# Edge biases of a graph attention layer made with turned edges as weights, inside the slots' sums; other pauses and carriers in attention

**Profiler page.** One profiled execution on the slowest core, in us unless ns is written; L12 is line 12 of the kernel. 1 busy time (PEld: TensorE's weight loads), 2 busy tenths in 40 slices (PEclk: granted clock), 3 DMA queues, 4 the chain that ended last, 5 costly groups with the idle time before them and its releaser, 6 DMA issues. The chain is left out here.

```text
span 2457.2 us, 58004 instructions
## 1 busy us (share of the span) xinstructions
PE 1835.9 (75%) x14721; PEld 1493.3 (61%) x14722; DVE 1596.1 (65%) x4853; ACT 1564.1 (64%) x3672; POOL 1738.9 (71%) x1783
## 2 busy tenths in 40 slices
PE   8877777777777777776388888888887888878645
PEld 7855555555555555555266766666676666666533
DVE  9644444444444444445277888888888888888766
ACT  8777777777777777775256666666666666666415
POOL 8077777777777777777777777777777777777415
PEclk9988888888888888888567777776877678776557
DMA  5233333333333333331244444444444444444232
GB/s 201 72 92 94 93 93 93 93 93 93 93 93 93 93 93 93 93 91 44 71 112 108 110 111 109 110 111 110 111 111 110 111 111 110 111 110 111 63 101 84
DMA packets 161607, 245.59 MB, mean 100 GB/s; under 512 B 44647, under 2 KB 105003, under 8 KB 161289
## 3 DMA queue, kind: packets, MB, share of 16 engines
q0 software_dynamic: 70528, 133.75, 22.0%
q1 hardware_dynamic: 83914, 107.72, 15.3%
q10 hardware_dynamic: 7111, 3.47, 0.5%
HBM read 216.09 MB, written 28.70 MB: 100 GB/s over the span
## 5 line engine op out<-in xcount | busy, mean ns | idle before, releaser
L1087 POOL DMA_INDIRECT attend_kv<-kv_rows,attend_rec x880 | 843.1, 958 | 276.4 <-issue 271.2
L624 POOL DMA_INDIRECT sorted_records<-rank_record,rank_row x832 | 803.6, 966 | 281.3 <-issue 245.1
L1151 PE MATMUL attend_sum_ps<-attend_wv,attend_hot 128*128 128x136 f32 x1760 | 369.5, 391 | 82.4 <-ACT attend_piece L1260 57.4
L1151 PEld LDWEIGHTS attend_sum_ps<-attend_wv,attend_hot 128*128 128x128 f32 x1760 | 343.7, 288 | 97.1 <-issue 96.8
L1116 PE MATMUL attend_q_ps<-q,attend_hot_t 128*128 x2640 | 346.9, 255 | 74.2 <-DVE attend_prod L1311 66.2
L822 DVE TENSOR_TENSOR rank_before<-rank_same_ps,below 128x512 bf16<-128x512 f32 x208 | 134.0, 686 | 354.3 <-PE rank_same_ps L674 354.3
L1116 PEld LDWEIGHTS attend_q_ps<-q,attend_hot_t 128*128 128x128 bf16 x2640 | 255.2, 105 | 159.9 <-issue 94.9
L1236 ACT CAST attend_hot<-attend_hot_b 128x1024 f32<-128x1024 bf16 x110 | 222.2, 2020 | 93.2 <-DVE attend_hot_b L1368 92.4
L1311 DVE TENSOR_TENSOR attend_prod<-attend_q_ps,attend_kv 128x512 f32<-128x512 f32 x220 | 142.2, 688 | 206.7 <-DMA attend_kv<-kv_rows,attend_rec 206.7
L717 PE MATMUL rank_project_ps<-w_kvq,rank_x_t 128*128 128x256 f32 x100 | 60.5, 708 | 283.0 <-ACT rank_x_t L782 283.0
L758 ACT ACTIVATE rank_off<-iota_r,neg_lo 128x128 bf16<-128x128 bf16 x800 | 245.0, 394 | 0.0
(11 more groups left out here) (293 smaller groups left out, 4127.6 us busy)
## 6 DMA issues: line engine op xcount, KB each, us to landing
rank_edges<-in_edge_attr SPq DMA_DIRECT2D x103, 512.0 KB
rank_lo_rows<-lo_by_tile SPq DMA_DIRECT2D x104, 256.0 KB, 3.8
attend_kv<-kv_rows,attend_rec POOLq DMA_INDIRECT x880
sorted_records<-rank_record,rank_row POOLq DMA_INDIRECT x832, 2.1
sorted_records<-prepare_blank POOLq DMA_DIRECT2D x8, 888.0 KB, 12.0
attend_rec<-sorted_records SPq DMA_DIRECT2D x110, 64.0 KB
merge_rows<-prepare_zero POOLq DMA_DIRECT2D x2, 1800.0 KB, 24.3
kv_rows<-rank_kv_out SPq DMA_DIRECT2D x49, 64.0 KB
```

What stands on the lines that cost most here:

```text
L624: pool.indirect_dma_start(rec_dram[:, :], bass.IndirectOffsetOnAxis(ap=row[:, v, t:t + 1], axis=0), record[:, v, t, :], None).then_inc(sca ...
L1087: pool.indirect_dma_start(kv[:, v, t, :], None, kv_dram[:, :], bass.IndirectOffsetOnAxis(ap=rec[:, v, t, H + 2:H + 3], axis=0)).then_inc(k ...
L1151: mm = pe.matmul(sum_ps[:, bank, i * W:(i + 1) * W], hot[:, u, t, :], wv[:, v % 4, t, :], start=True, stop=True)
```

**Old kernel.**

| what | value |
|---|---|
| median of 3 runs | 2457.83 us (2457.75 to 2458.64) |
| the profiled execution: its own time, its span | 2458.89 us, 2457.2 us |
| busy, share of the span: PE / DVE / ACT / POOL | 75% / 65% / 64% / 71% |
| 400 to 600 us (ranking), busy of 200 us: PE / DVE / ACT / POOL | 142.2 / 96.6 / 140.9 / 150.8 us |
| the same stretch, granted TensorE clock | 0.83 |
| 1600 to 1800 us (attention), busy of 200 us: PE / DVE / ACT / POOL | 164.0 / 164.0 / 124.7 / 151.7 us |
| the same stretch, granted TensorE clock | 0.76 |
| slot products of one step (24 of 128 x 52, bf16), first to last, at 604 us | 0.8 us |

**Computes.**

```python
q = (x @ q_w.T + q_b).reshape(n, 8, 16)      # k and v the same way
row, col = src, dst
scores = einsum('ehd,ehd->eh', q[row], k[col]) / sqrt(16)
scores = scores + edge_emb @ eb_w.T + eb_b   # the edge biases, 8 per edge
seg_max = segment_max(scores, row, n)
exp_scores = exp(scores - seg_max[row])
attn = exp_scores / (segment_sum(exp_scores, row, n)[row] + 1e-10)
out = segment_sum(attn[..., None] * v[col], row, n).reshape(n, 128)
x = layernorm(x + out @ out_w.T + out_b)
```

**Change tried.** In ranking the biases are no longer a tile of their own that ScalarE copies and TensorE turns back. Each tile's turned edges are loaded as weights and the 128 x 8 bias matrix runs through them, straight into the slots' PSUM bank, right behind the slots' products of the same step; the bias vector is added when VectorE moves the sums into the records. The copies of the turned edges to SBUF now wait for the slots of two steps before, where they waited for the biases. In attention GpSimd has four conditions to wait for in a step, ahead of its tiles 1, 3, 5 and 7, where it had one ahead of tile 4; TensorE has fewer carriers there, and the keys are turned after the shifted key columns.

```diff
-            "w_eb": sb("w_eb", [P, G, G * H], F32), "b_eb": sb("b_eb", [1, G * H], F32),
+            "w_eb": sb("w_eb", [P, H], F32), "b_eb": sb("b_eb", [P, H], F32),
...
-        def biases(k, v):
...
-            o = bias_ps[0:GH, 0:P]
-            pe.matmul(o, c["b_eb"][:], c["ones"][0:1, :], start=True, stop=False)
-            for t in range(G):
-                mm = pe.matmul(o, c["w_eb"][:, t, :], edges_t[:, u, t, :], start=False, stop=(t == G - 1))
-            mm.then_inc(bias_ready, 1)
...
         def slots(k, v):
...
-            pe.wait_ge(bias_t_kept, s + 1)
-            pe.sem_inc(c["carrier"], 1)
-            pe.transpose(slot_ps[:, G * BC:G * BC + GH], bias_t[:, u, :], c["ident"][0:GH, 0:GH]).then_inc(slots_ready, 1)
+            pe.wait_ge(edges_kept, 2 * s + 2)
+            for t in range(G):
+                mm = pe.matmul(slot_ps[:, G * BC + t * H:G * BC + (t + 1) * H], edges_t[:, u, t, :], c["w_eb"][:], start=True, stop=True)
+            mm.then_inc(slots_ready, 1)
...
         def keep_edges(k, v):
...
                 if not until(k, v, 2):
-                    act.wait_ge(bias_ready, s - 1)
+                    act.wait_ge(slots_ready, s - 1)
                 act.copy(edges_t[:, u, 4 * q:4 * q + 4, :], edge_ps[:, q]).then_inc(edges_kept, 1)
...
-            act.wait_ge(bias_ready, s + 1)
-            act.copy(bias_t[:, u, :], bias_ps[0:GH, 0:P]).then_inc(bias_t_kept, 1)
...
-            dve.tensor_copy(record[:, v, :, 0:H].bitcast(F32),
-                            slot_ps[:, G * BC:G * BC + GH].rearrange("p (t h) -> p t h", t=G)).then_inc(meta_kept, 1)
+            dve.tensor_tensor(record[:, v, :, 0:H].bitcast(F32), slot_ps[:, G * BC:G * BC + GH].rearrange("p (t h) -> p t h", t=G),
+                              bcast(c["b_eb"][:], 1, G), ALU.add).then_inc(meta_kept, 1)
...
     def attend_on_pool(pool):
...
-                if t == G // 2 and not until(k, v, 4):
-                    pool.wait_ge(turned, s - 1)
+                if t == 1 and not until(k, v, 8) and inside(*off(k, v, 1)):
+                    pool.wait_ge(lo_turned, 2 * s + 3)
+                    pool.sem_inc(c["carrier"], 1)
+                if t == 3 and not until(k, v, 8):
+                    pool.wait_ge(sums_ready, NB * (s - 4))
+                    pool.sem_inc(c["carrier"], 1)
+                if t == 5 and not until(k, v, 8):
+                    pool.wait_ge(q_ready, 2 * s + 1)
+                    pool.sem_inc(c["carrier"], 1)
+                if t == 7 and not until(k, v, 8):
+                    pool.wait_ge(turned, s)
                     pool.sem_inc(c["carrier"], 1)
...
         def turn_scores(k, v):
...
                 pe.wait_ge(score_ready, s + 1)
-                pe.sem_inc(c["carrier"], 1)
             if ago:
                 pe.wait_ge(max_ready, s)
-                pe.sem_inc(c["carrier"], 1)
+            pe.sem_inc(c["carrier"], 1)
```

More of the change, by code:

```diff
@@ L153, in constants @@
         w_perm = sb("w_perm", [P, D], F32)
-        b_raw = sb("b_raw", [1, 3 * D + H], F32)
+        b_raw = sb("b_raw", [1, 3 * D], F32)
         w_ps = psum("w_ps", [P, 8, P], F32)
@@ L225, in _ @@
             act.dma_start(c["b_out"][:], out_b.rearrange("(a n) -> a n", a=1)).then_inc(w_in, 16)
-            act.dma_start(b_raw[0:1, 3 * D:], eb_b.rearrange("(a n) -> a n", a=1)).then_inc(w_in, 16)
+            act.dma_start(c["b_eb"][:], eb_b.rearrange("(a n) -> a n", a=1).broadcast_to([P, H])).then_inc(w_in, 16)
             act.wait_ge(w_in, 16 * 10)
@@ L231, in _ @@
             act.activation(c["b_kvq"][:, 2 * D:], b_raw[:, 2 * D:3 * D], ACT.Copy, scale=DH ** -0.5).then_inc(biases_kept, 1)
-            act.copy(c["b_eb"][:].rearrange("a (t h) -> a t h", t=G), bcast(b_raw[:, 3 * D:], 1, G))
             act.wait_ge(w_turned, 1)
@@ L252, in then @@
                 dve.wait_ge(split, n[0])
-            then(dve.memset(c["w_eb"][:], 0.0))
             dve.wait_ge(const_done, 7)
@@ L270, in _ @@
             dve.wait_ge(w_turned, 1)
-            for t in range(G):
-                dve.tensor_copy(c["w_eb"][:, t, t * H:(t + 1) * H], w_ps[:, 4, 0:H])
+            dve.tensor_copy(c["w_eb"][:], w_ps[:, 4, 0:H])
 def bucket_rows(dram, k, tail):
@@ L500, in rank @@
     next_r = sb("next_r", [P, 2, G + 1, BC], BF16)
-    bias_t = sb("bias_t", [GH, 2, P], F32)
     picked = sb("picked", [P, G, BC], F32)
@@ L524, in rank @@
     slot_ps = psum("slot_ps", [P, 512], F32)
-    bias_ps = psum("bias_ps", [P, 512], F32)
     edges_in = [sem(f"edges_in{u}") for u in range(2)]
     scattered = [sem(f"scattered{v}") for v in range(4)]
-    bias_t_kept = sem("bias_t_kept")
-    edges_turned, edges_kept, bias_ready = map(sem, ("edges_turned", "edges_kept", "bias_ready"))
+    edges_turned, edges_kept = map(sem, ("edges_turned", "edges_kept"))
     lo_in = [sem(f"lo_in{v}") for v in range(4)]
@@ L676, in same @@
                 mm.then_inc(same_ready, 1)
-        def biases(k, v):
-            s, u = 4 * k + v, v % 2
-            pe.wait_ge(edges_kept, 2 * s + 2)
-            pe.sem_inc(c["carrier"], 1)
-            if not until(k, v, 1):
-                pe.wait_ge(bias_t_kept, s)
-                pe.sem_inc(c["carrier"], 1)
-            o = bias_ps[0:GH, 0:P]
-            pe.matmul(o, c["b_eb"][:], c["ones"][0:1, :], start=True, stop=False)
-            for t in range(G):
-                mm = pe.matmul(o, c["w_eb"][:, t, :], edges_t[:, u, t, :], start=False, stop=(t == G - 1))
-            mm.then_inc(bias_ready, 1)
         def slots(k, v):
@@ L724, in step @@
                 turn_edges(*ahead(k, v))
-            biases(k, v)
             if not until(k, v, 1):
@@ L937, in tile_buckets @@
             dve.wait_ge(ended_ready, 1)
-            dve.wait_ge(bias_ready, SI)
+            dve.wait_ge(slots_ready, SI)
             for at in range(0, T, P):
@@ L1160, in turn_keys @@
                 pe.wait_ge(keys_ready, s + 2)
-                pe.sem_inc(c["carrier"], 1)
+            if ago:
+                pe.wait_ge(carried_ready, s)
             if own:
                 pe.wait_ge(keys_kept, s + 1)
[L1164 to L1169, removed]
+            pe.sem_inc(c["carrier"], 1)
             if own:
@@ L1172, in turn_keys @@
                 mm = pe.matmul(key_ps[0:GH, P:P + 1], c["wrap"][:], key_t[:, (v - 1) % 4, P - 1:P], start=False, stop=True)
+            if more:
+                mm = pe.transpose(key_ps[0:GH, 0:P], keyf[:, (v + 1) % 4].rearrange("p t h -> p (t h)"), c["ident"][:])
             if ago:
```

**Estimate beforehand.** Ranking was taken as bound by GpSimd's scatter issue and a ScalarE-TensorE loop; 1.3 us later in one step less about 0.2 us saved gave 1.1 us per pair, times 52 is +57 us: 2514 us, range 2464 to 2545 us.

**After the run.** Run time went up by 0.93%.

The changed kernel takes 2480.83 us (median, 2478.15 to 2482.78) against 2457.79 us before: ratio 1.0093, 95% interval 1.0080 to 1.0106. It is 23 us slower. The profiled execution spans 2478.7 us.

What follows compares the result with a forecast made beforehand.

Steps and rivals of the forecast that it cites:

- what bounds the ranking: Ranking: GpSimd's scatter issue and a closed loop of ScalarE and TensorE, about 20.4 us per two steps, pace it together.
- the wait that the change puts in: Ranking: copies of turned edges wait for slots carrying biases, ready near 619.2 us; copies end 1.3 us later than bias copy.
- whatever enters it is paid in full: Ranking, ScalarE-TensorE loop: any added time counts whole; 1.1 us per pair, times 52 pairs, is +57 us.
- The four pauses in attention: Attention, GpSimd's four waits in a step: what they wait for lies 1 to 5 us back, counted as zero.
- The strongest way to the other side: Ranking: weight loads hide, biases cost almost nothing, loop falls below GpSimd's floor, about 2444 us; faster had 0.13.

**Why the prediction was right in direction and wrong in size.**

The forecast was +56 us, to 2514 us, slower with a chance of 0.80; the kernel became 23 us slower. The time lies in the range, but the change is less than half of what was forecast.

- **Right: what bounds the ranking.** It was read as a closed loop of ScalarE and TensorE beside GpSimd's steady issue of scatters. With two more buffers, so that the copies of the turned edges need not wait for the slots, the kernel took 2449.09 us against 2456.64 us before: the loop left the path, GpSimd's issue was what remained, and VectorE waited for its scatters (294.2 us in 600 us of ranking).
- **Right: the wait that the change puts in; a little too large: its size.** The forecast worked the slots out from the rows: the end of the edges' turning, the slots' products, then 16 passes at 0.108 us for a float32 weight load of 128 x 128. They came 3.5 us after the turning began, and 3.8 us were forecast. The 16 passes took 1.8 us from the first start to TensorE's next operation (626.94 to 628.73 us), 0.112 us each. The Trainium skill, TensorE: Matmul & The Clock Gate, section LDWEIGHTS (loading the stationary operand), says that the time of a weight load goes by the weights' columns and not by their rows; by its formula 128 columns take 0.107 us, an estimate. The 0.112 us a pass, with 128 weight columns and 8 moving ones at a granted clock of 1.00, are close to it. Compared where the clock rises at the same place, 4.9 us after the copy of the turned node rows starts, a pair of ranking steps became 0.8 us longer (20.57 to 21.34 us); 1.1 us were forecast.
- **Wrong: "whatever enters it is paid in full".** The step that failed is the multiplication, 1.1 us per pair of steps times 52 pairs; with the 0.8 us it would still have given 42 us, and the ranking lost 22.5 us. The loop's length over many pairs is not the sum of its parts. TensorE's granted clock falls to 0.50 (1.2 GHz) while TensorE waits for the turned node rows, and goes back to 1.00 (2.4 GHz) in the projection, the table or the work right behind them. In the kernel before the rises come 20.48 us apart, and in the changed kernel too, seven times out of eight, although its pairs then last 21.34 to 20.49 us. A pair that starts later against the rise runs more at 2.4 GHz, takes back about half of its lateness, and so the loop is drawn to 20.48 us per pair. Two runs show it. With 0.49 us of TensorE work added to the kernel before in every step, the pairs stayed at 20.48 us and the time did not change (2457.52 us against 2456.64; in full it would have been about 2482 us): 0.58 us more of waiting for the biases was made up by 0.30 us less for the table and 0.28 us less for the turned edges. With the bias products put ahead of the slots in the changed kernel, pairs began at 20.18 us, grew to 20.48 us, and the time was 2456.70 us (in full, 2444 us, or 2449 us at GpSimd's pace).
- **The main cause of the 23 us.** The edges' copies wait 3.4 us for the slots in every second step, which makes the loop just too long to settle at 20.48 us per pair. The pairs come down, 20.59, 20.55, 20.51, 20.49 us, never quite to 20.48 us, until a rise comes 23.9 us after the one before instead of 20.48 us; that pair has its table and nearly all of its turned edges at 1.2 GHz and lasts 22.12 us, and the next ones work the rest off. Eight pairs lose 3.4 us, the stage 22.5 us. Taking 0.7 us out of that wait gave back the whole loss. Why the rise fails to come in that eighth pair stays open: in the seventh it came 3.14 us after the copy of the turned node rows started, and 20.48 us later, 3.13 us after the next such start, it did not come.
- **Not the cause: the time at the lower clock as such.** In the changed kernel TensorE is granted 1.2 GHz for 10 us of an ordinary pair instead of 6.8 us. With the biases ahead of the slots it is so for as long, and the kernel is as fast as before.
- **The four pauses in attention** were counted as zero. With the ranking changed alone the kernel took 2475.86 us, ratio 1.0079 against 1.0093 for the whole change: they are worth a few us at most, and the intervals don't tell that from nothing.
- **The strongest way to the other side** was that the weight loads hide and the time is about 2444 us. They did not hide: the 16 passes stand in the wait with their 1.8 us. While the copies waited for the biases at all, even a loop made 0.7 us shorter than the changed one did not stay below 20.48 us per pair. And GpSimd's pace, where it was reached, gave 2449.09 us.

**What to carry to other kernels.**

Where a stage's period is the same to a hundredth of a us for hundreds of us, although no engine is full, ask what holds it, before adding durations: a loop in which TensorE waits so long in each period that its clock falls (5 to 8 us here) can be held by the rhythm of the clock's rises, as this one was. In such a loop small savings and small additions can be worth nothing, and one more small step can cost a slip of several us. To gain, take the wait out of the loop altogether (here, two more buffers), and look at the lengths of single periods and at the place of the clock's rise in each, not at their mean.

**What the runs showed of the hardware.**

That a loop can lock to TensorE's clock was not expected. In the kernel before the clock rose at 512.9, 533.4, 553.8, 574.3 and 594.8 us, 20.48 us apart, in step with the loop. With work added to it the rise came 3.5 us after the copy of the turned node rows started, where it had come after 4.75 us, and the clock was low for 3.4 us of a pair; in the changed kernel with its biases ahead of the slots the clock was low for 10 us; and the period was 20.48 us in all three. In the changed kernel itself the rises kept 20.48 us, but for one in eight, while the pairs lasted 21.34 to 20.49 us. The Trainium skill, TensorE: Matmul & The Clock Gate, Part 1 (the HAM clock gate), says that the window in which the clock gate looks at activity is free-running and does not start anew with the kernel. The runs agree in so far as the distance of the rises stays the same while the loop's own period is another; what fixes that distance no run here shows.
